# A decoder layer on eight cores: LayerNorm 2 and 3 by a subtraction, with the reciprocal deviation moved into selectors and scales, and a re-ordered weight and softmax schedule

## The diff under test

LayerNorm 2 and 3 no longer make a shift on VectorE and normalise on ScalarE. VectorE subtracts the mean right after the moments, and the product with 1/sqrt(variance) goes, on GpSimd, into the layer selectors (`sel_r`) and into the two scales of the quantiser (`x_r`). The loads of gate, up and down are halved, and the third of the four key/query groups (group 2) goes ahead of up instead of behind it; the fourth stays between up and down. The softmax bias is made by ScalarE instead of VectorE. GpSimd's weight passes are called by halves of a chunk, and the calls on all four engines are re-ordered.

```diff
@@ loads
-            for g in range(GROUPS):
-                sp.dma_start(wkq_raw[:, g], wkq[g]).then_inc(wkq_in[g], 16)
-                if g < 2:
-                    sp.dma_start(ffn_raw[:, g]..., (gate_w, up_w)[g]).then_inc(w_in[g], 16)
-            sp.dma_start(ffn_raw[:, 2]..., down_w).then_inc(w_in[2], 16)
+            group(0)
+            ffn(0, 0)
+            ffn(0, 1)
+            group(1)
+            group(2)
+            ffn(1, 0)
+            ffn(1, 1)
+            group(3)
+            ffn(2, 0)
+            ffn(2, 1)
@@ GpSimd: rstd(i, h)
                 nc.gpsimd.tensor_tensor(ln_rstd[:, i, h:h + 1], ln_var[:, i, h:h + 1], minus_half[:, 0:1], ALU.pow).then_inc(ln_ready[i][h], 1)
+                if i > 0:
+                    pool.wait_ge(ln_ready[i][h], 1)
+                if i == 1:
+                    pool.wait_ge(masks_ready, 1)
+                    nc.gpsimd.tensor_scalar(sel_r[:, h], layer_sel[:, h], ln_rstd[:, 1, h:h + 1], None, ALU.mult).then_inc(sel_ready[h], 1)
+                if i == 2:
+                    pool.wait_ge(inputs_ready, 2)
+                    nc.gpsimd.tensor_scalar(x_r[:, h], sc[:, SC_X:SC_X + 2], ln_rstd[:, 2, h:h + 1], None, ALU.mult).then_inc(x_r_ready[h], 1)
@@ ScalarE
-            def normalise(i, h, dst):
-                act.wait_ge(ln_shifted[i][h], 1)
-                nc.scalar.activation(dst, res[:, h], ACT.Identity, bias=ln_shift[:, i, h:h + 1], scale=ln_rstd[:, i, h:h + 1]).then_inc(xn_ready[i][h], 1)
+            def row_biases(half, m):
+                act.wait_ge(min_ready[half], 2 * m + 2)
+                n = H // (4, 2)[half]
+                nc.scalar.mul(row_bias[:, half, n * m:n * m + n], row_min[:, half, n * m:n * m + n], EXP_SCALE).then_inc(bias_ready[half], 1)
@@ ScalarE's calls
             exp1(2)
+            weight_magic(3)
             exp1(3)
...
-            weight_magic(3)
...
-            normalise(1, 1, xn2[:, 1])
@@ VectorE: moments(i, h, src)
                 nc.vector.tensor_scalar(ln_var[:, i, h:h + 1], ln_mv[:, i, h, 1:2], LN_EPS, None, ALU.add).then_inc(ln_vared[i][h], 1)
+                nc.vector.tensor_scalar(xn2[:, h], src, ln_mv[:, i, h, 0:1], None, ALU.subtract).then_inc(xn_ready[i][h], 1)
@@ VectorE: softmax(half, m)
-                dve.wait_ge(min_ready[half], 2 * m + 2)
-                n = H // (4, 2)[half]
-                nc.vector.tensor_scalar(row_bias[:, half, n * m:n * m + n], row_min[:, half, n * m:n * m + n], EXP_SCALE, None, ALU.mult).then_inc(bias_ready[half], 1)
@@ VectorE: select_layers, x_scales
-                    add = nc.vector.scalar_tensor_tensor(res[:, h], y_ps[h][q % 2][:, i], layer_sel[:, h, l:l + 1], res[:, h], ALU.mult, ALU.add)
+                    add = nc.vector.scalar_tensor_tensor(res[:, h], y_ps[h][q % 2][:, i], sel_r[:, h, l:l + 1], res[:, h], ALU.mult, ALU.add)
...
-                block_scales([t.unsqueeze(1) for t in small], [SC_X])
+                dve.wait_ge(x_r_ready[h], 1)
+                block_scales([t.unsqueeze(1) for t in small], [x_r[:, h, 0:1]])
-                quotients(x_y[:, h], xn3[:, h], R_X, small[INV]).then_inc(x_y_ready[h], 1)
+                quotients(x_y[:, h], xn3[:, h], x_r[:, h, 1:2], small[INV]).then_inc(x_y_ready[h], 1)
@@ VectorE's calls
             softmax(0, 0)
-            weight_amax(2)
+            weight_amax(2, 0)
             softmax(1, 0)
+            softmax(0, 1)
             weight_quotients(2)
-            softmax(0, 1)
+            weight_amax(2, 1)
             softmax(1, 1)
+            weight_quotients(3)
+            copy_diagonal()
             weight_max(2, 1)
-            copy_diagonal()
             weight_scales(2, 1)
             shift_diagonal(1)
             attention_weights(1)
-            weight_quotients(3)
...
-            shift(2, 0)
+            x_scales(0)
             hidden_product(1, 0)
-            x_scales(0)
+            quantise_x(0)
             hidden_product(1, 1)
-            quantise_x(0)
@@ GpSimd's calls ahead of the first rstd of LayerNorm 2
-            weight_round(2)
-            weight_quotients(4)
-            weight_scale(0)
-            rstd(1, 1)
+            weight_sum(2, 0)
+            weight_sum(2, 1)
+            weight_round(2, 0)
+            weight_round(2, 1)
+            weight_sum(3, 0)
+            weight_quotients(4, 0)
+            weight_quotients(4, 1)
+            weight_sum(3, 1)
+            weight_round(3, 0)
+            weight_round(3, 1)
+            weight_sum(4, 0)
+            weight_quotients(5, 0)
+            weight_round(4, 0)
+            weight_scale(0, 0)
+            rstd(1, 1)
```

More of the change, by code:

```diff
@@ L153, in decoder_layer @@
         wkq_in = [sem(f"wkq_in{g}") for g in range(GROUPS)]
-        w_in = [sem(f"{n}_in") for n in ("gate", "up", "down")]
+        w_in = [[sem(f"{n}_in{f}") for f in range(2)] for n in ("gate", "up", "down")]
         wv_in, wo_in = sem("wv_in"), sem("wo_in")
@@ L162, in decoder_layer @@
         ln_ready = [[sem(f"ln{i}_ready{h}") for h in range(HALVES)] for i in range(3)]
-        ln_shifted = [[sem(f"ln{i}_shifted{h}") for h in range(HALVES)] for i in range(3)]
+        sel_ready = [sem(f"sel{h}_ready") for h in range(HALVES)]
+        x_r_ready = [sem(f"x{h}_r_ready") for h in range(HALVES)]
+        inputs_ready = sem("inputs_ready")
         xn_ready = [[sem(f"xn{i}_ready{h}") for h in range(HALVES)] for i in range(3)]
@@ L265, in _, with group, ffn @@
             sp.dma_start(x_all[:], x).then_inc(x_in_done, 16)
-            for g in range(GROUPS):
+            def group(g):
                 sp.dma_start(wkq_raw[:, g], wkq[g]).then_inc(wkq_in[g], 16)
-                if g < 2:
-                    sp.dma_start(ffn_raw[:, g].rearrange("p (c h) -> p c h", h=E), (gate_w, up_w)[g]).then_inc(w_in[g], 16)
-            sp.dma_start(ffn_raw[:, 2].rearrange("p (c i) -> p c i", i=I), down_w).then_inc(w_in[2], 16)
+            def ffn(n, f):
+                rows = slice(f * IC // 2, (f + 1) * IC // 2)
+                if n < 2:
+                    sp.dma_start(ffn_raw[:, n, chunk(n, f)].rearrange("p (c h) -> p c h", h=E), (gate_w, up_w)[n][:, rows]).then_inc(w_in[n][f], 16)
+                else:
+                    sp.dma_start(ffn_raw[:, n, chunk(n, f)], down_w[:, f]).then_inc(w_in[n][f], 16)
+            group(0)
[8 more added lines that the diff above has]
+            ffn(2, 1)
             sp.dma_start(wv_raw[:], wv_down).then_inc(wv_in, 16)
@@ L333, in product, with weight_quotients, weight_sum, weight_round @@
                 nc.gpsimd.tensor_tensor(kq_prod[:, k], kq[:, k, 0], kq[:, k, 1], ALU.mult).then_inc(prod_ready, 1)
[L335 to L342, removed]
             def parts_of(ap):
                 return [ap[:, i * CHUNK // 2:(i + 1) * CHUNK // 2] for i in range(2)]
-            def weight_round(w):
+            def weight_quotients(w, i):
+                pool.wait_ge(down_inv_ready, 1)
+                pool.wait_ge(w_rounded, 2 * w - 2)
                 n, f = CHUNKS[w]
-                y, m, q = parts_of(w_y[:, w % 2]), parts_of(w_m[:, w % 2]), parts_of(wq4(n, f))
-                pool.wait_ge(w_m_ready, w + 1)
[L352 to L359, removed]
+                nb = NB_W // 4
+                inv = w_s[:, n, INV, (2 * f + i) * nb:(2 * f + i + 1) * nb]
+                nc.gpsimd.tensor_tensor(blocks_of(parts_of(w_y[:, w % 2])[i]), blocks_of(parts_of(ffn_raw[:, n, chunk(n, f)])[i]), spread(inv), ALU.mult).then_inc(w_y_late, 1)
+            def weight_sum(w, i):
+                y, m = parts_of(w_y[:, w % 2])[i], parts_of(w_m[:, w % 2])[i]
+                pool.wait_ge(w_m_ready, w + 1)
+                nc.gpsimd.tensor_tensor(y, y, m, ALU.add).then_inc(w_sum, 1)
+            def weight_round(w, i):
+                n, f = CHUNKS[w]
+                y, m = parts_of(w_y[:, w % 2])[i], parts_of(w_m[:, w % 2])[i]
+                pool.wait_ge(w_sum, 2 * w + i + 1)
+                nc.gpsimd.tensor_tensor(parts_of(wq4(n, f))[i], y, m, ALU.subtract).then_inc(w_rounded, 1)
+            def weight_scale(w, i):
                 pool.wait_ge(w_clipped, w + 1)
@@ L362, in weight_scale @@
                 nb = NB_W // 4
[L363 to L366, removed]
+                q = parts_of(wq4(n, f))[i]
+                s8 = w_s[:, n, S8, (2 * f + i) * nb:(2 * f + i + 1) * nb]
+                nc.gpsimd.tensor_tensor(blocks_of(q), blocks_of(q), spread(s8), ALU.mult).then_inc(w_done, 1)
             def hidden_scale(h, j):
@@ L388, in _ @@
             rstd(0, 1)
-            find_layers()
+            attention_residual()
             product(0)
             product(1)
+            find_layers()
             product(2)
             product(3)
-            attention_residual()
             product(4)
+            weight_sum(0, 0)
+            weight_sum(0, 1)
+            weight_round(0, 0)
+            weight_sum(1, 0)
             product(5)
-            weight_round(0)
+            weight_sum(1, 1)
+            weight_round(0, 1)
```

(107 more changed lines are left out.)

38 lines of the change are left out of this document (16 added, 22 removed).

## The computation

```python
x = x + attn(_layernorm(x))                    # LayerNorm 1, 16 heads of 64
x = x + xattn(_layernorm(x), itok, ctx_1024)   # LayerNorm 2
x = x + ffn(_layernorm(x), gate, up, down)     # LayerNorm 3

# attn: x is (256, 256) for each batch entry
scores = triu(K @ Q.T / 8); scores[scores == 0] = float32 min
attn = softmax(scores)                         # only its diagonal is used:
v_down = einsum('nbss,nbsd->nbsd', attn, inputs @ WV_down)
return inputs + mean over heads of (v_down @ WV_up)

# xattn: each token takes one matrix of ctx_1024 by its layer index
w = ctx_1024[itok]                             # one 256 x 256 matrix per token, by its index
return einsum('bsd,sod->bso', x, w)

# ffn: inputs, weights and hidden are rounded to fp4 in blocks of 16 (e4m3 block scales)
hidden = silu(q(x) @ q(gate).T) * (q(x) @ q(up).T)      # 1024 wide
return q(hidden) @ q(down).T
```

## Baseline

| | |
|---|---|
| median of 3 runs | 123.72 us (123.44 to 124.86) |
| the profiled execution | 123.51 us, span 121.7 us on its slowest core |
| VectorE busy | 91.5 us (75%) |
| TensorE matmuls busy | 89.8 us (74%) |
| GpSimd busy | 63.1 us (52%) |
| ScalarE busy | 56.1 us (46%) |
| chain that ended last | VectorE 44%, TensorE 33%, DMA 11%, ScalarE 3%, GpSimd 1% |
| DMA in the first 30 us | 285 to 350 GB/s in most slices |

### Profiler output for the unedited kernel

How to read it: one execution, slowest core, us unless ns; L and a number is a source line. 1 busy time by engine, 2 the same in 40 slices (tenths; PEclk the granted TensorE clock), 3 DMA queues, 4 the chain that set the end, 5 groups by cost and what they waited for, 6 DMA issues and landing times.

```text
span 121.7 us, 1289 instructions; the slowest of 8 cores (118.7 to 121.7 us)
## 1 busy us (share of the span) xinstructions
PE 89.8 (74%) x370; PEld 58.9 (48%) x370; DVE 91.5 (75%) x206; ACT 56.1 (46%) x130; POOL 63.1 (52%) x87
## 2 busy tenths in 40 slices
PE   3977856999999799969769989539998019002671
PEld 3955636788688588748333347314432003001430
DVE  0513557999999889899789777447496999999961
ACT  4013010367974999999297700075007423403330
POOL 6672220172899992019499299884926000603510
PEclk9999888578888888888866888885788755855566
DMA  3899999999800000000400400044001200040001
GB/s 80 211 285 323 315 323 345 350 323 331 293 16 3 0 3 5 0 0 0 86 1 0 86 0 0 0 86 86 0 0 38 48 3 5 0 86 0 0 23 63
DMA packets 8359, 11.62 MB, mean 95 GB/s; under 512 B 6560, under 2 KB 6816, under 8 KB 7456
## 3 DMA queue, kind: packets, MB, share of 16 engines
q1 hardware_dynamic: 8352, 11.54, 32.3%
HBM read 9.70 MB, written 0.26 MB: 82 GB/s over the span
## 4 chain that ended last, share of the span: by engine, by line
DVE 44%; PE 33%; DMA 11%; issue 4%; ACT 3%; POOL 1%; SPq 1%; DVEq 0%
PE bank L689 16%; DMA ffn_raw<-up_w 11%; PE bank L581 5%; DVE w_y L913 5%; DVE T L849 4%; DVE w_s L859 4%; PE bank L671 3%; DVE row_min L852 3%; DVE kq L929 2%; PE bank L611 2%; DVE bank L928 2%; DVE h_s L1015 2%; DVE bank L913 2%; DVE bank L1010 2%; ACT xn L424 2%
## 5 line engine op out<-in xcount | busy, mean ns | idle before, releaser
L689 PE MATMUL bank<-ctx_sb,xn2T 128*128 128x512 f32 x32 | 20.2, 795 | 0.9 <-ACT xn2T L489 0.9
L581 PE MATMUL bank<-xnT,wkq_raw 128*128 128x256 f32 x64 | 18.5, 453 | 1.7 <-DMA wkq_raw<-wkq 1.1
L365 POOL TENSOR_TENSOR ffn_raw<-ffn_raw,w_s 128x512 bf16<-128x512 bf16 x12 | 12.7, 1077 | 12.3 <-DVE ffn_raw L916 12.3
L581 PEld LDWEIGHTS bank<-xnT,wkq_raw 128*128 128x128 f32 x64 | 14.3, 228 | 5.0 <-DMA wkq_raw<-wkq 1.5
L353 POOL TENSOR_TENSOR w_y<-w_y,w_m 128x512 f32<-128x512 f32 x12 | 13.6, 1154 | 5.6 <-ACT w_m L476 5.6
L356 POOL TENSOR_TENSOR ffn_raw<-w_y,w_m 128x512 bf16<-128x512 f32 x12 | 14.6, 1235 | 0.0
L333 POOL TENSOR_TENSOR kq_prod<-kq 128x256 f32<-128x256 f32 x8 | 6.0, 746 | 14.7 <-ACT kq L506 14.7
L689 PEld LDWEIGHTS bank<-ctx_sb,xn2T 128*128 128x128 f32 x32 | 7.8, 253 | 10.9 <-issue 9.1
L859 DVE TENSOR_REDUCE w_s<-ffn_raw 128x128 f32<-128x2048 f32 x3 | 6.8, 2281 | 7.6 <-DMA ffn_raw<-gate_w 4.8
L506 ACT ACTIVATE kq<-bank 128x512 f32<-128x512 f32 x8 | 4.8, 596 | 16.3 <-PE bank L581 16.3
L982 DVE SCALAR_TENSOR_TENSOR res<-bank,layer_sel,res 128x256 f32<-128x256 f32 x16 | 7.7, 482 | 4.6 <-PE bank L689 4.3
(11 more groups left out here) (142 smaller groups left out, 176.8 us busy)
## 6 DMA issues: line engine op xcount, KB each, us to landing
wkq_raw<-wkq SPq DMA_DIRECT2D x4, 512.0 KB, 12.6
ctx_sb<-ctx_t SPq DMA_DIRECT2D x2, 1024.0 KB, 26.1
ffn_raw<-gate_w SPq DMA_DIRECT2D x1, 1024.0 KB, 9.5
ffn_raw<-up_w SPq DMA_DIRECT2D x1, 1024.0 KB, 14.0
ffn_raw<-down_w SPq DMA_DIRECT2D x1, 1024.0 KB, 17.4
wv_raw<-wv_down SPq DMA_DIRECT2D x1, 1024.0 KB, 19.3
wo_sb<-wv_up SPq DMA_DIRECT2D x1, 1024.0 KB, 21.8
x_all<-x SPq DMA_DIRECT2D x1, 258.0 KB, 3.0
```

The source lines that it names most:

```text
L365: last = nc.gpsimd.tensor_tensor(blocks_of(q), blocks_of(q), spread(s8), ALU.mult)
L581: m = nc.tensor.matmul(dst, w[:, c], xnT[:, c], start=(c == 0), stop=(c == EC - 1))
L689: m = nc.tensor.matmul(y_ps[h][q % 2], xn2T[:, h, c], ctx_sb[:, 2 * q:2 * q + 2, c], start=(c == 0), stop=(c == EC - 1))
```

## Timing with the edit

The kernel now needs 1.0% more time.

| | before | after |
|---|---|---|
| median | 123.76 us (122.65 to 124.95, 20 runs) | 124.79 us (123.86 to 125.18, 20 runs) |
| ratio | | 1.0101, 95% interval 1.0074 to 1.0128 |
| span of the profiled execution, slowest core | 121.7 us | 123.1 us |
| VectorE, TensorE busy | 91.5, 89.8 us | 91.1, 91.2 us |
| ScalarE, GpSimd busy | 56.1, 63.1 us | 54.7, 65.8 us |

What follows compares the result with a forecast made beforehand. VectorE was taken to set the pace up to 52 us and from 93 us, LayerNorm and cross matmuls alternating between. Gains 2.4 + 0.5 + 1.0 less losses 0.5 and 1.3 made 2.1 us: 121.6 us, range 119.4 to 123.6.

Steps and rivals of the forecast that it cites:

- LayerNorm 2, both halves: the shift and ScalarE's pass go: From variance to transposes in each half, VectorE's subtraction replaces a 1.56 us path: about 1.2 us gained each, 2.4 together.
- LayerNorm 3 of half 0, its scale behind two GpSimd operations: Same pass lost there, but the scale waits for two GpSimd operations and a hidden 0.69 us product emerges: 0.5 us gained.
- VectorE's bias operations against chunk 3's quotients and passes: Before the attention weights: 1 us gained by removing bias operations, 1.3 us lost to chunk 3's quotients and ScalarE passes.
- opening: group ahead of up: At the loads, up's weights land about 1.6 us later, the halved reduction gives back 1.1: 0.5 us lost.
- The premise that VectorE sets the pace up to 52 us: From 16.6 us on VectorE is nearly never idle, so it was taken as the limit up to 52 us.
- The softmax stage: Stage before 52 us holding two terms: 1 us gained from bias operations, 1.3 us lost to weight chunk 3.
- The four bias operations of VectorE: Before 52 us they held VectorE 2.85 us together; part would move as waiting, so 1 us gain was counted.
- the rival that made this stage the cause of a slowdown: ScalarE limits softmax, adding 2.2 us and more; GpSimd's longer list delays selectors: 124.6 us. No chance of its own given.

## Looking back

### Why the prediction was wrong

The main cause of the slowdown is the load order: the third key/query group was put ahead of up's weights. With the order of those loads alone undone, the changed kernel took 122.35 us (0.9865 of the kernel before) against 124.79 us (1.0101), and the kernel before with that order alone took 126.47 us (1.0218). It works in two steps: up's maximum came 1.49 us later, and TensorE, which waits for it in order with four pairs of projections behind, idled 2.17 to 3.55 us and then, on most cores, ran them at a granted clock of 0.50, its lower level of 1.2 GHz. With 12 matmuls that nobody reads put into that wait the changed kernel took 122.97 us although the maximum came no earlier. So on the slowest core, which is the time, most of the cost is the clock (1.8 of 2.4 us); on a middle core it is 1.2 of 3.7 us, and the rest is the late data.

Point by point; forecast and measured as changes of the medians over the cores, in us, from one traced execution of each kernel:

| step of the prediction | forecast | measured |
|---|---|---|
| LayerNorm 2, both halves: the shift and ScalarE's pass go | -2.4 | -1.0 and -1.0 |
| LayerNorm 3 of half 0, its scale behind two GpSimd operations | -0.5 | -1.0, of which 0.8 came back in the last stage |
| VectorE's bias operations against chunk 3's quotients and passes | -1.0 + 1.3 | +0.5 (21.7 to 22.2) |
| opening: group ahead of up | +0.5 | +3.1 |
| LayerNorm 3 of half 1: not in the sum | 0 | +0.4 |
| sum | -2.1 | +1.85 (the rest is 0.05) |

The medians of 20 runs moved by 1.03 us and not by 1.85. The opening varies most: the mean of three traced executions with the old load order and the old calls up to the first scores, against the mean of two with the new, is +1.9 us instead of +3.1.

**The step that failed is the opening.** It put up's weights 1.6 us later, took 1.1 off for the halved reduction, and counted 0.5. The first number was right (with up whole, 1.57 us), the second was not: the maximum came 1.49 us later with halves as well. On core 3 of the changed kernel the first half was reduced at 16.18 us and the second landed only at 18.89, where whole it was being reduced at 16.6 to 17.3 with the same order of loads; on four more cores VectorE waited for the second half, until 16.9 to 19.0 us. The later landing of the second half ate what the shorter reduction gave. The rest of the 3.1 was not in the sum at all: a clock that falls where TensorE waits. The 32 projection matmuls took 10.57 us instead of 8.67. The profile before had shown it, on three cores of eight: its slowest core ran from 20 to 26 us at 0.63, and a core of the same run that kept 1.00 was 3 us shorter. A wait of 2.3 us ahead of eight microseconds of matmuls should have been priced at both clock levels. On the clock the Trainium skill, page "TensorE: Matmul & The Clock Gate", section "Part 1: The HAM clock gate (the "warmup" mystery)", names 1.2 and 2.4 GHz as its two levels, the lower behind idle time; the trace agrees (0.50 behind the wait, 0.81 where the wait was filled).

The same cost returns at the value product of half 1: on four cores, the three slowest among them, the clock was 0.63 there and the product took 5.77 us instead of 4.46. The sum had nothing for this either. With the weight chunk's quotients and passes moved back, all cores had 4.46 us, but the next stages gave it back.

**The premise that VectorE sets the pace up to 52 us was wrong.** From the first scores to the attention transpose of half 1 TensorE was idle for 0.7 us of 21.8 on six of the eight cores of the kernel before, and for 0.46 us of 22.2 in the changed one. So what was taken from VectorE there could bring these cores 0.7 us at most, and little of what delays TensorE in the opening can be caught up.

**LayerNorm was right in mechanism and 0.2 us too large in each place.** From the end of the variance to the transposes it took 0.32 us instead of 1.57, as forecast. In half 1 0.36 us came back between the transpose and the cross matmul, for the copy on ScalarE now stood behind two score copies (0.82 us idle instead of 0.46); in half 0 it did not, and there the value product ahead of it took 4.49 instead of 4.37 us. But the gain needs GpSimd out of the way. With the LayerNorm part alone in the kernel before, it took 129.3 us; with GpSimd held off in two places, 121.6 us (0.9738). What the prediction missed here is a cost without a line of its own: short VectorE operations that take 0.17 us alone can take 1.1 us beside GpSimd. In the changed kernel three of them did, on every core, on the block scales of x in half 1; before, none. Timelines of VectorE and, in the second fence, of GpSimd in the changed kernel:

```profile
82.57 1.14 DVE L958 TENSOR_TENSOR x_s<-x_s 128x16 f32<-128x16 f32 x1
83.74 1.08 DVE L959 SCALAR_TENSOR_TENSOR x_s<-x_s 128x16 f32<-128x16 f32 x1
84.74 1.09 DVE L960 TENSOR_TENSOR x_s<-x_s 128x16 f32<-128x16 f32 x1
85.87 0.25 DVE L961 RECIPROCAL x_s<-x_s 128x16 f32<-128x16 f32 x1
```

```profile
83.64 1.15 POOL L377 TENSOR_TENSOR w_y<-w_y,w_m 128x512 f32<-128x512 f32 x1
84.75 2.06 POOL L392 TENSOR_TENSOR ffn_raw<-ffn_raw,w_s 128x512 bf16<-128x512 bf16 x2
```

The first two end within 0.1 us of the starts of GpSimd's next operations, at 83.64 and 84.75, and the three held the first select of half 0 to 87.02 us, for which TensorE idled 0.84 us. The Trainium skill, page "SBUF — State Buffer", section "SBUF: two separate sides", calls the port pair that the two engines share an exclusive lock, held for the whole instruction by whichever started first; the trace agrees: each stretched operation took about one GpSimd operation (1.03 to 1.15 us), while the reciprocal behind them kept its 0.25.

**The softmax stage was right as a sum, not in its terms.** With chunk 3's quotients and passes moved back, the stage from the first scores to the attention transpose of half 1 took 0.64 us less, so they cost half of the 1.3 forecast. Of that, 0.46 us was TensorE's wait for the attention weights, and without it TensorE had no idle time left. The four bias operations of VectorE, with the rest of the new order there, gave about 0.1 us by difference, not 1: TensorE limits the stage, and VectorE now waited for ScalarE's copies in their place (1.90 us at 34.7 and 1.52 us at 44.1). They were not run alone. Moved back, chunk 3 left the kernel at 125.02 us, so the rival that made this stage the cause of a slowdown was wrong in its place, though it named the right side; that its 124.6 us stand near the 124.79 measured is luck.

**LayerNorm 3 of half 0** gained the 0.5 us and as much again, but 0.8 us came back in the last stage. By the order of the calls, hidden products and a clip that had filled waits now follow one another there; this was not tried alone.

How the rest of the difference between the changed kernel (124.79 us) and the one with LayerNorm alone and GpSimd held off (121.6 us) splits up beyond the loads was not tried.

### What to carry to other kernels

A load that feeds a small matmul at the head of an in-order queue is worth more than its bytes: what it delays must be priced again at TensorE's lower clock, on the slowest core, since that core is the time. Before taking work off an engine that is nearly always busy, look whether another one is busier in that stage: here TensorE was idle for 0.7 us of 21.8. Where such a wait can't be removed, put ready work ahead of it in the queue, or even matmuls that nobody reads. And before moving short VectorE operations, look at what GpSimd does at that microsecond; a wait added to GpSimd can be worth more than the operation removed from VectorE.

### What the runs showed of the hardware that was not expected

- Twelve useless matmuls made a kernel faster than the same without them: 0.992 of the kernel before against 1.0101, with the clock from 20 to 26 us at 0.81 to 0.99 instead of 0.50 to 0.65.
- In one run of one kernel, seven cores spanned 117.1 to 119.3 us, and one spanned 122.1 us: its data had come 1.8 us later, it had waited 2.35 us and then got a clock of 0.50.
- With three waits of TensorE of 0.35 to 0.61 us ahead of it, the clock of the value product fell to 0.63 on four of eight cores of one run (5.77 us instead of 4.46) and stayed at 0.81 on the other four.
- Loading up in two halves of 512 KB in place of one of 1024 KB did not bring its maximum forward (19.49 us against 19.57 us behind the same group).
- Five VectorE operations of 16 columns took 0.17 us each alone and 1.07 to 1.85 us beside GpSimd. That is 4.8 of the some 7 us by which one core was longer than the rest; GpSimd began 0.04 us ahead of them there and 0.16 us behind the last of them on three cores looked at.
